# Order of the maxima's turn in the attention loop, and of the products in the tail, of a gated cross-attention kernel

### Which function is being tuned?

```python
x = x + jnp.tanh(g_xattn[0]) * attention(_layernorm(x), ctx_512)   # x (4, 256, 256), ctx (4, 256, 64)
x = x + jnp.tanh(g_ffn[0]) * ffn(_layernorm(x))
# attention: 16 heads, K = 128, DIM_Q = 256, D_C = 64, D_CQ = 192, R = 64
q_hk = (hidden_q @ Wq.T).reshape(b, s, H, K)
q_big = jnp.einsum('bshk,hkq->bshq', q_hk, w_kc_q)
kv_rope = kv_c * cos[None] + _rotate_half(kv_c) * sin[None]
q_r = jnp.einsum('bshq,hqr->bhsr', q_big, W_qr)
k_r = jnp.einsum('bld,hdr->bhlr', kv_rope, W_kr)
attn = jax.nn.softmax(jnp.einsum('bhsr,bhlr->bhsl', q_r, k_r), axis=-1)
ctx_c = jnp.einsum('bhsl,bld->bhsd', attn, kv_rope)
out = jnp.einsum('bhsd,hkd->bshk', ctx_c, w_kc_kv).reshape(b, s, H * K) @ Wo.T
# ffn: x @ (weight * scale_weight[:, None]).T + bias
```

### What was edited?

The turn of the maxima goes ahead of the queries in every step. The load of the small folding weights (wkr) is joined with that of wq from the third pair on, and the FFN's loads are issued later. The context products of a step are issued as all high halves, then all low ones. In the tail the projection is divided in the same way, the FFN product of a tile stands after six of the eight pairs rather than three, and parts of VectorE's order change.

```diff
-        SHORT = (STEPS - 6, STEPS - 5, STEPS - 4, STEPS - 2)
...
             reload(f1w[:], w_f1[1], f1_done, 1, f1w_in)
-            reload(wkr[:], w_kr[1], f2_done, 1, wkr_in)
-            reload(wq[:], w_q[1], f3_done, 1, wq_in)
-            load(gate[:], gates.partition_broadcast(P), gate_in)
+            reload(wkr, w_qk[1, :, 2 * DM:], f2_done, 1, wkr_in)
+            reload(wqk[:, 0:2 * DM], w_qk[1, :, 0:2 * DM], f3_done, 1, wq_in)
+            copy_queries(0, 0)
+            reload(f1w[:], w_f1[2], f1_done, 2, f1w_in)
             load(ffn_raw[:], w_ffn, ffn_in)
             load(rowo[:], rows_o.partition_broadcast(P), small_in)
-            copy_queries(0, 0)
-            reload(f1w[:], w_f1[2], f1_done, 2, f1w_in)
-            reload(wkr[:], w_kr[2], f2_done, 2, wkr_in)
+            load(gate[:], gates.partition_broadcast(P), gate_in)
...
                     if b == 0 and p <= NP - 3:
-                        reload(wq[:], w_q[p + 2], f3_done, p + 2, wq_in)
+                        reload(wqk[:], w_qk[p + 2], f3_done, p + 2, wq_in)
...
-                    if b == 3 and p <= NP - 4:
-                        reload(wkr[:], w_kr[p + 3], f2_done, p + 3, wkr_in)
...
                 nc.vector.bn_stats(st2[:, i, :], x1[:, i, :]).then_inc(st2_set, 1)
+                v.wait_ge(st2_set, t + 1)
+                nc.vector.bn_aggr(mv2[:, i, :], st2[:, i, :]).then_inc(var2_set, 1)
+                if 2 <= t <= 4:
+                    normed_low(t - 2)
                 if t > BY_DMA:
                     normed_low(t - 1)
-                v.wait_ge(st2_set, t + 1)
-                nc.vector.bn_aggr(mv2[:, i, :], st2[:, i, :]).then_inc(var2_set, 1)
...
-            def values(p, b):
+            def values_high(p, b):
 
                 g = 4 * p + b
-                wait(pe, plo_set, g + 1)
+                wait(pe, phi_set, g + 1)
                 wait(pe, cx_set, g)
                 for h in range(2):
                     for c in range(SC):
                         at = (2 * h + c) * (DC + 1)
                         for j in range(SC):
                             ph = p_hi[:, b, j, h, P * c:P * c + P]
+                            vh, vl = v_hi[:, SC * b + j, :], v_lo[:, SC * b + j, :]
+                            mm(ps_c[:, at:at + DC + 1], ph, vh, at + j == 0, False)
+                            mm(ps_c[:, at:at + DC], ph, vl, False, False)
+
+            def values_low(p, b):
+
+                g = 4 * p + b
+                wait(pe, plo_set, g + 1)
+                for h in range(2):
+                    for c in range(SC):
+                        at = (2 * h + c) * (DC + 1)
+                        for j in range(SC):
                             pl = p_lo[:, b, j, h, P * c:P * c + P]
-                            vh, vl = v_hi[:, SC * b + j, :], v_lo[:, SC * b + j, :]
-                            mm(ps_c[:, at:at + DC + 1], ph, vh, j == 0, False)
-                            mm(ps_c[:, at:at + DC], ph, vl, False, False)
-                            ins = mm(ps_c[:, at:at + DC + 1], pl, vh, False, j == SC - 1)
+                            ins = mm(ps_c[:, at:at + DC + 1], pl, v_hi[:, SC * b + j, :], False, h + c + j == 3)
                 ins.then_inc(pv_done, 1)
...
-                    short = (p <= NP - 3 and b == 3) or g in SHORT
-                    if looks_1 and not short:
+                    if looks_1:
                         turn_maxima(p1, b1)
                     if is_at_most(p, NP - 2) or b + 3 < B:
                         queries_next(p + (b + 3) // B, (b + 3) % B)
-                    if looks_1 and short:
-                        turn_maxima(p1, b1)
...
             def project(t, first, end):
...
+                for p in range(first, min(end, LAST)):
+                    mm(ps_o(t), ct_hi[:, t % 2, p, :], n_hi[:, p, :], p == 0, False)
+                    mm(ps_o(t), ct_hi[:, t % 2, p, :], n_lo[:, p, :], False, False)
+                if first == 0:
+                    if t < 2:
+                        pe.wait_ge(early_set, 2 * t + 2)
+                    else:
                         pe.wait_ge(ctlo_set, t - 1)
-                    pe.wait_ge(nlo_set, LAST)
...
+                for p in range(first, min(end, LAST)):
+                    mm(ps_o(t), ct_lo[:, t % 2, p, :], n_hi[:, p, :], False, False)
...
-            turn_last(3)
             for t in range(NT - 5):
-                project(t + 3, 0, 3)
+                project(t + 3, 0, 6)
+                if t == 0:
+                    turn_last(3)
                 linear_mm(t)
-                project(t + 3, 3, NP)
+                project(t + 3, 6, NP)
```

More of the change, by code:

```diff
@@ L47, with flamingo_kernel @@
 TINY = 1e-20
-def flamingo_kernel(nc, x, kv_tables, identity, w_f1, w_q, w_kr, w_o,
+def flamingo_kernel(nc, x, kv_tables, identity, w_f1, w_qk, w_o,
                     w_ffn, rows_o, gates, out):
@@ L68, in flamingo_kernel @@
         f1w = sb("f1w", [QC, 2 * 2 * K + 2 * 2 * R])
-        wq = sb("wq", [P, 2, DM])
-        wkr = sb("wkr", [P, P])
+        wqk = sb("wqk", [P, 2 * DM + P])
+        wq = wqk[:, 0:2 * DM].rearrange("k (h n) -> k h n", h=2)
+        wkr = wqk[:, 2 * DM:]
         wo = sb("wo", [P, 2 * DC + 2 * DM])
@@ L269, in _ @@
             load(ident_sb[:], identity, ident_in)
-            load(wkr[:], w_kr[0], wkr_in)
+            load(wkr, w_qk[0, :, 2 * DM:], wkr_in)
             load(kvp[:, 0:KV_1], kv_tables[:, 0:KV_1], kvp_in[0])
-            load(wq[:], w_q[0], wq_in)
+            load(wqk[:, 0:2 * DM], w_qk[0, :, 0:2 * DM], wq_in)
             load(x_sb[:, 2:4, :], x[:, 2:4, :], x_in[1])
@@ L317, in _ @@
             put_maxima(0, 1)
-            reload(wq[:], w_q[2], f3_done, 2, wq_in)
+            reload(wqk[:], w_qk[2], f3_done, 2, wq_in)
             copy_queries(0, 3)
@@ L326, in _ @@
             put_maxima(1, 0)
-            reload(wkr[:], w_kr[3], f2_done, 3, wkr_in)
             copy_queries(1, 2)
@@ L922, in _ @@
             last_low(2)
-            normed_low(0)
             residual(2)
@@ L926, in _ @@
             result(0)
-            normed_low(1)
             residual(3)
             result(1)
-            normed_low(2)
             residual(4)
             result(2)
-            normed_low(3)
             residual(5)
             residual(6)
+            normed_low(3)
             normed_low(4)
@@ L963, in fold_2 @@
                 wait(pe, g_set, p + 1)
-                wait(pe, wkr_in, 16 * (p + 1))
-                mm(ps_w(p, 2)[:, 0:P], g_sb[:], wkr[:], True, True).then_inc(f2_done, 1)
+                if p < 2:
+                    wait(pe, wkr_in, 16 * (p + 1))
+                else:
+                    wait(pe, wq_in, 16 * (p + 1))
+                mm(ps_w(p, 2)[:, 0:P], g_sb[:], wkr, True, True).then_inc(f2_done, 1)
             def fold_3(p):
@@ L1053, in values @@
                             ph = p_hi[:, b, j, h, P * c:P * c + P]
+                            vh, vl = v_hi[:, SC * b + j, :], v_lo[:, SC * b + j, :]
[8 more added lines that the diff above has]
+                        for j in range(SC):
                             pl = p_lo[:, b, j, h, P * c:P * c + P]
-                            vh, vl = v_hi[:, SC * b + j, :], v_lo[:, SC * b + j, :]
-                            mm(ps_c[:, at:at + DC + 1], ph, vh, j == 0, False)
-                            mm(ps_c[:, at:at + DC], ph, vl, False, False)
-                            ins = mm(ps_c[:, at:at + DC + 1], pl, vh, False, j == SC - 1)
+                            ins = mm(ps_c[:, at:at + DC + 1], pl, v_hi[:, SC * b + j, :], False, h + c + j == 3)
                 ins.then_inc(pv_done, 1)
+            def values(p, b):
+                values_high(p, b)
+                values_low(p, b)
             def turn_last(b):
@@ L1230, in project @@
                 if first == 0:
+                    pe.wait_ge(nlo_set, LAST)
                     if t == 0:
                         pe.wait_ge(qlo_set, STEPS)
-                        pe.wait_ge(early_set, 2)
+                        pe.wait_ge(early_set, 1)
                     elif t == 1:
                         pe.wait_ge(max_set, 2 * STEPS - 1)
-                        pe.wait_ge(early_set, 4)
+                        pe.wait_ge(early_set, 3)
                     else:
@@ L1239, in project @@
                         pe.wait_ge(cthi_set, t - 1)
-                        pe.wait_ge(ctlo_set, t - 1)
-                    pe.wait_ge(nlo_set, LAST)
[L1242 to L1250, removed]
-                if end == NP:
-                    ins.then_inc(o_done, 1)
+                for p in range(first, min(end, LAST)):
[4 more added lines that the diff above has]
+                        pe.wait_ge(early_set, 2 * t + 2)
+                    else:
+                        pe.wait_ge(ctlo_set, t - 1)
+                for p in range(first, min(end, LAST)):
+                    mm(ps_o(t), ct_lo[:, t % 2, p, :], n_hi[:, p, :], False, False)
+                if end == NP:
```

(9 more changed lines are left out.)

### Where does the old version spend its time?

How to read it: one execution, slowest core, us unless ns; L and a number is a source line. 1 busy time by engine, 2 the same in 40 slices (tenths; PEclk the granted TensorE clock), 3 DMA queues, 4 the chain that set the end, 5 groups by cost and what they waited for, 6 DMA issues and landing times.

```text
span 168.2 us, 4824 instructions
## 1 busy us (share of the span) xinstructions
PE 160.8 (96%) x1750; PEld 141.6 (84%) x1750; DVE 129.7 (77%) x309; ACT 122.8 (73%) x243; POOL 130.1 (77%) x148
## 2 busy tenths in 40 slices
PE   7988998999999999999999799999999999999993
PEld 5567877897998899799889779989987899999992
DVE  3589896688788788888778767888998847766674
ACT  3658798887898788889888678988888594533520
POOL 0468986598988889888888959889998998877401
PEclk9999999999999999999999999999999999999999
DMA  5996143525563665456776655444546111122204
GB/s 153 283 260 201 36 96 79 161 56 126 145 165 85 168 163 118 130 140 158 95 180 155 113 131 141 97 95 102 106 94 145 31 31 35 33 66 64 62 0 156
DMA packets 28230, 19.57 MB, mean 116 GB/s; under 512 B 19504, under 2 KB 23088, under 8 KB 28208
## 3 DMA queue, kind: packets, MB, share of 16 engines
q1 hardware_dynamic: 28208, 19.28, 46.7%
HBM read 9.63 MB, written 1.05 MB: 64 GB/s over the span
## 4 chain that ended last, share of the span: by engine, by line
PE 79%; DVE 5%; DMA 4%; POOL 3%; issue 2%; SPq 2%; ACT 2%; POOLq 0%; DVEq 0%; ACTq 0%
PE ps_t L948 25%; PE ps_a L948 20%; PE ps_s L948 15%; PE ps_c L948 14%; DMA x_sb<-x_rows_dram 4%; PE ps_s L1042 2%; SPq L265 2%; DVE q_hl L747 2%; POOL p_lo L476 1%; DVE stats L713 1%; DVE mx L754 1%; ACT q_hl L518 1%; POOL wffn_lo L441 1%; POOL v_lo L430 1%; PE ps_s L1069 1%
## 5 line engine op out<-in xcount | busy, mean ns | idle before, releaser
L476 POOL TENSOR_TENSOR p_lo<-p_f,p_hi 128x1024 f16<-128x1024 f32 x32 | 68.6, 2144 | 13.0 <-ACT p_hi L576 13.0
L754 DVE TENSOR_REDUCE mx<-ps_s 128x2 f32<-128x512 f32 x64 | 44.1, 691 | 14.1 <-PE ps_s L948 13.2
L559 ACT ACTIVATE p_f<-ps_t 128x1024 f32<-128x1024 f32 x32 | 32.7, 1023 | 11.8 <-PE ps_t L948 11.7
L576 ACT ACTIVATE p_hi<-ps_t 128x1024 f16<-128x1024 f32 x32 | 32.7, 1023 | 0.0
L747 DVE TENSOR_TENSOR q_hl<-ps_a,q_hl 64x256 fp32r<-64x256 f32 x64 | 27.1, 423 | 2.1 <-ACT q_hl L518 0.7
L518 ACT ACTIVATE q_hl<-ps_a 64x256 fp32r<-64x256 f32 x64 | 24.1, 377 | 5.3 <-PE ps_a L948 4.0
L948 PEld LDWEIGHTS ps_c<-v_hi,p_hi 128*128 128x128 f16 x256 | 23.7, 99 | 5.0 <-issue 4.1
L948 PE MATMUL ps_c<-v_hi,p_hi 128*128 128x65 f16 x256 | 26.9, 196 | 0.5 <-POOL p_lo L476 0.5
L948 PE MATMUL ps_s<-k_hi,q_hl 128*128 128x256 f32 x128 | 26.4, 290 | 0.6 <-DVE q_hl L747 0.6
L948 PE MATMUL ps_c<-v_lo,p_hi 128*128 128x64 f16 x256 | 26.7, 193 | 0.0
L948 PE MATMUL ps_c<-v_hi,p_lo 128*128 128x65 f16 x256 | 26.7, 193 | 0.0
(11 more groups left out here) (166 smaller groups left out, 371.8 us busy)
## 6 DMA issues: line engine op xcount, KB each, us to landing
q_hm<-q_hl SPq DMA_DIRECT2D x32, 128.0 KB, 2.3
wo<-w_o_dram SPq DMA_DIRECT2D x8, 320.0 KB, 3.5
f1w<-w_f_dram SPq DMA_DIRECT2D x8, 288.0 KB, 3.5
wq<-w_q_dram SPq DMA_DIRECT2D x8, 256.0 KB, 3.3
out_dram<-x_sb SPq DMA_DIRECT2D x8, 128.0 KB, 1.8
ct<-ch SPq DMA_TRANSPOSE x33, 3.0
x_sb<-x_rows_dram SPq DMA_DIRECT2D x2, 256.0 KB, 4.0
wkr<-w_kr_dram SPq DMA_DIRECT2D x8, 64.0 KB, 2.4
```

What stands on the lines that cost most here:

```text
L476: nc.gpsimd.tensor_tensor(p_lo[:, b].rearrange("p j h s -> p (j h s)"), p_f32[:, b % 2, :], p_hi[:, b].rearrange("p j h s -> p (j h s)"), ...
L559: nc.scalar.activation(p_f32[:, b % 2, :], scores_t, ACT.Exp)
L576: nc.scalar.activation(p_hi[:, b].rearrange("p j h s -> p (j h s)"), scores_t, ACT.Exp).then_inc(phi_set, 1)
L754: nc.vector.tensor_reduce(mx[:, b, 2 * h:2 * h + 2], ps_s[:, h, :].rearrange("p (c l) -> p c l", c=SC), AX_X, ALU.max).then_inc(max_set, 1)
```

### What were the times without the change?

| what | before |
|---|---|
| time, median of 3 runs (169.07 to 169.6) | 169.24 us |
| the profiled execution's own time | 169.96 us |
| its span | 168.2 us |
| PE busy | 160.8 us (96%) |
| DVE busy | 129.7 us (77%) |
| ACT busy | 122.8 us (73%) |
| POOL busy | 130.1 us (77%) |
| chain that ended last, PE's share | 79% |
| granted TensorE clock, whole span | 1.00 |

### What happened to the run time?

Slower: a run takes 1.4% more time than it did.

The changed kernel takes 171.72 us (median of 4 runs, 171.1 to 172.05), the kernel before 169.16 us (168.85 to 169.6). The ratio is 1.0145, with a 95% interval of 1.0101 to 1.0189: it is 2.5 us slower. Three of 25 further runs of the kernel before, made beside the experiments, fell in a slower state (170.71 to 172.15 us), and no comparison here uses them.

A forecast was written before the change was run, and what follows sets the result against it. The prediction took TensorE to bound the kernel from 40 to 160 us. Eight waits add 4.5 us, gains together take off about 1.4 us, which leaves 3 us: 172.1 us, range 170.4 to 173.3 us.

The forecast's parts named there:

- TensorE has no slack in the loop, so a wait is paid in full: Loop, 40 to 160 us: TensorE is busy nearly all the time, so an added wait has no slack to hide in.
- The size of the eight waits: Eight loop steps where the turn now needs the previous step's second maximum: 5 x 0.49 + 3 x 0.70 = 4.5 us more.
- TensorE's only large stall, at 95 us, shrinks by 0.5 to 0.95 us: Loop: the 0.95 us stall shrinks by 0.5 to 0.95 us, as TensorE comes later and one load in four steps goes.
- That stall comes from a row of maxima, which the turned scores read, put late by the SyncE queue: Loop: the 0.95 us stall stands ahead of scores whose maxima row the SyncE queue put late.
- The high halves of the first context products fill the wait for the low half of the probabilities (p_lo), 0.4 us: First context products: TensorE is free some 0.4 us before p_lo is whole at 27.95 us; high halves can fill that.
- In the tail the last turned context no longer waits, 0.15 us, and the earlier aggregation shortens the last residual's chain, 0.2 us: Tail: gains of about 0.15 us at the last context's turn and about 0.2 us from earlier aggregation in the last residual.
- FFN products moved within a full TensorE stream give nothing: FFN products: moving them within a full TensorE stream was claimed to gain nothing.
- The counter-case, that only the gains stay, for 168.2 us: Eight waits replace time TensorE would lose anyway to late maxima rows: 168.2 us; chance 0.09 of faster by over 0.3%.

### Why was the prediction right?

The main cause is a wait on VectorE. Eight times in the loop TensorE now stands before the turn of the maxima until VectorE has finished the second maximum of the step before. With that order alone changed the kernel took 172.34 us, 3.9 us more than the runs of the kernel before beside it (2.5 to 5.3 us by the interval; 3.2 us by the medians). With that order alone put back in the changed kernel it took 168.25 us. With that maximum taken over half of the keys, which shortens it by 0.27 us, the changed kernel took 169.46 us, while the kernel before with the same edit stayed where it was (ratio 0.9995). All else in the change is worth about 1 us. The whole change was forecast at 172.1 us and measured at 171.72 us.

The Trainium skill, "TensorE: Matmul & The Clock Gate", "Step-by-step: what each phase is for", says that weight loads may be pulled ahead of matmuls in flight while the matmuls stay in program order. The trace agrees: the first product of the queries starts at 90.97 us, 0.11 us after the turn that waited, though its operands were long there, and its weight load starts at 90.93 us, while the turn (90.86 us, 0.27 us long) was in flight.

Point by point:

- **TensorE has no slack in the loop, so a wait is paid in full: right.** It was the only engine without idle time between 40 and 128 us, but for one stall. The order changed alone lost 3.99 us in the eight steps by its trace and 2.5 to 5.3 us by its time. The one place with slack is that stall, at 95 us: the step with it is 1.1 us shorter in the traces with the new order, though part of that may be the run.
- **The size of the eight waits: right in the place, too large in the sum.** 4.5 us were forecast (0.49 us in each of five steps, 0.70 us in each of three); 2.12 + 1.84 = 3.96 us were measured (0.42 and 0.61 us). The forecast start of the scores after the turn was almost exact: in one of the five the scores begin 0.49 us later than before, relative to the turn of the step before. What was left out is that in the old order the scores stand right behind the turn, and their two products are then 0.32 us and not 0.23 us from the next group (90.57 to 90.89 us before, 91.75 to 91.98 us after). So the old order pays 0.08 to 0.09 us in such a step, and the new one does not.
- **TensorE's only large stall, at 95 us, shrinks by 0.5 to 0.95 us: right for the profiled pair, wrong as a term of the median.** The step with it became 1.06 us shorter. But it was taken from one trace as if each run had it. A second trace of the same kernel has 0.22 us in its place, and the kernel before with a shorter maximum has none. Of the two reasons that were given, that TensorE comes later has support: with the order alone changed and the loads as before the stall was gone, and the turned scores that had stalled began at 95.79 us in the kernel before and, without a stall, at 95.84 us in the changed one. That one load is joined is not enough: with the order put back and the load joined, 0.21 us remained. Each is one trace, of a stall that differs between runs.
- **That stall comes from a row of maxima, which the turned scores read, put late by the SyncE queue: only part of it.** In the first trace the transposing DMA holds the queue for 2.35 us from 90.66 us and the maxima row is issued at 93.05 us; in the second it holds it for 1.43 us from 90.98 us and the row goes at 92.46 us. But with the order put back the row was issued at 90.97 us and the turned scores still waited until 94.57 us. What goes with their start is when the transposing DMA issued just ahead of the row lands: it was issued at 90.66 us and landed 4.9 us later in the first trace, and the turned scores began at 95.79 us; with the order put back it was issued at 89.72 us and landed 4.6 us later, and they began at 94.57 us. Why it landed so late (2.3 us is common elsewhere in these traces) stays open.
- **The high halves of the first context products fill the wait for the low half of the probabilities (p_lo), 0.4 us: right, a little small.** The stretch from the third to the fourth turn became 0.53 us shorter in all three traces with the split products, and in none without.
- **In the tail the last turned context no longer waits, 0.15 us, and the earlier aggregation shortens the last residual's chain, 0.2 us: right.** The first took about 0.2 us off; another 0.16 us came ahead of it, near the first projections, but not in the trace with the order put back, so it is not a gain of the tail alone. The last residual's chain became 0.20 us shorter.
- **FFN products moved within a full TensorE stream give nothing: no trace speaks against it, but VectorE's new order in the tail was left out of the sum.** In two of the four traces with the old tail the transposing DMA of the fourth tile's rows took about 3.8 us to land and held VectorE, then the residual behind the copy, then TensorE, for 0.64 us in the second trace of the unchanged kernel (29.97 us from the last turn to the transposition of the sixth tile's rows, against 29.33 us in the first). In two of the three traces with the new tail that DMA was late as well (3.3 and 3.5 us, against 2.4 to 2.5 us in the other three traces) and held ScalarE for 1.15 and 1.27 us, but neither VectorE nor TensorE. The moved FFN products are not the reason, as only those of the first three tiles move. What differs is VectorE's copy of the fourth tile's low half, which now stands behind two more residuals. So the new order gives room for a late DMA, by these traces; no run isolates it, so this is a reading, not a proof. The times fit: 167.61 to 168.78 us in 10 runs with the new tail and the old order of the turn, 168.01 to 170.29 us in 22 runs of the kernel before. The stall at 95 us differs between runs too, so they do not single out the tail.
- **The counter-case, that only the gains stay, for 168.2 us: it did not come, and its price does not fit the sum.** 1.4 us of gains from 169.24 us give 167.8 us. With the old order put back, which leaves only the gains, 168.25 us were measured.

The gains were forecast at 1.4 us against a loss of 4.5 us. With the old turn the rest of the change measured 1.0 us (0.4 to 1.7 us by the interval), against a loss of 3.9 us by the ratio of the kernel with the order alone changed. Both terms were somewhat too large and their errors offset each other, so that 172.1 us lies within 0.4 us of the measured 171.72 us is in part luck.

### What carries over to other kernels?

An order in a full in-order stream is a deadline for every engine that feeds it. To cost a move, take the end of the producer from its own timeline, compare it with the time at which the full engine would arrive, and count the difference in each step in which it is positive; here that gave the loss of each of eight steps within 0.1 us. The wait that a profile lists is less than the loss: 0.27 us against 0.42 us in five of the steps, 0.47 us against 0.61 us in three. The place that suits one step need not suit the next: the same turn fits ahead of the queries where a fold of 0.5 to 0.66 us stands in the step before, and behind them where none or only a short one does. A large stall that appears once in a trace should not go into the sum for a median until a second trace shows it.

### What was not expected?

- Halving the elements of the maximum took it from 0.69 us (128x512) to 0.42 us (128x256), not to half.
- The same program had a stall of 0.95 us in one trace and 0.22 us in another, without any change in the granted clock (1.0 in both). The SyncE queue issues a put of a maxima row (0.66 us), a copy of queries (0.50 us), a weight load (0.58 us) and a transposing DMA (1.22 us) in a step, which is 2.96 us of a step of about 3.1 to 3.7 us. One long issue is not always enough to stall TensorE: in the kernel before with the shorter maximum the transposing DMA of that step took 2.14 us to issue and there was no stall, but the weight load ahead of it took 0.58 us, against 1.63 us in the trace with the stall.
- In five of the eight steps TensorE showed no idle time at all once the maximum was shorter, and the step still lost 0.15 us: the turn came 0.06 us after the maximum, and only the overlap with the matmul ahead was gone.
- A gain of the chain in one place can be lost further on: the second trace of the kernel before was 0.90 us ahead by the last turn and only 0.2 us at the end.
